# The low-bit test of the feed-forward weights on VectorE instead of ScalarE, two pieces at a time

### What does this kernel compute?

```python
for i in range(N_LAYER):                      # 4 layers
    residual = h if residual is None else h + residual
    h = mamba_mixer(rmsnorm(residual, norm_w[i]), ...)
...
# in the mixer, a recurrence over the 1024 tokens:
dA = jnp.exp(dt_t[..., None] * A)
h = dA * h + (dt_t * u_t)[..., None] * B_t[:, None, :]
y_t = jnp.einsum('ben,bn->be', h, C_t)
...
# feed-forward; _tlin(x, w, s) is einsum('bsi,oi->bso', x, w) * s, w holds -1, 0 and 1
h = jax.nn.silu(_tlin(h, w1_w, w1_s)) * _tlin(h, w2_w, w2_s)
h = jax.nn.gelu(_tlin(h, h1_w, h1_s), approximate=False)
h = jax.nn.gelu(_tlin(h, h2_w, h2_s), approximate=False)
return _tlin(h, w3_w, w3_s)
```

### What was edited?

The test leaves ScalarE (an Abs over one piece with its sum) and becomes an operation of VectorE over two pieces: their low halves are added, and the operation's accumulated result is the maximum of these sums. The 11 pieces make 6 operations, the last of which takes piece 10 twice. They stand at places 2, 3.5, 5.5, 7.5, 8.5 and 10.5 of the stage; those on ScalarE stood at 1.75 to 12.5. The semaphore low_made counts 6 in place of 11, so a buffer is refilled once its pair is done, and TensorE sums 6 columns.

```diff
--- before.py
+++ after.py
@@ -8,7 +8,7 @@
 F32 = mybir.dt.float32
 F32R = mybir.dt.float32r
 I32 = mybir.dt.int32
-I16 = mybir.dt.int16
+U16 = mybir.dt.uint16
 
 P = 128
 CORES = 8
@@ -49,6 +49,7 @@
 BUFFERS = 5
 
 PIECES = (2 * DIM * HIDDEN + 2 * HIDDEN * HIDDEN + HIDDEN * DIM) // (DIM * HIDDEN)
+PAIRS = (PIECES + 1) // 2
 STAGES = LAYERS * HALVES
 STATE_ONLY = STAGES - HALVES
 
@@ -86,10 +87,9 @@
     "states": {"squares": 3, "normalise": 3, "hnT": 3.5, "x0": 4.75, "x1": 4.75, "x2": 6.75, "x3": 7, "conv0": 7.25,
                "conv1": 7.75, "silu": 8, "xdb": 8, "dt0": 9.75, "dt1": 9.75, "dt2": 9.75, "dt3": 9.75, "exp0": 9.75,
                "exp1": 10, "ln0": 11, "ln1": 11, "dtT0": 12, "dtT1": 12.75, "dtT2": 22.75, "dtT3": 26.5},
-    "last": {"low0": 1.75, "squares": 3, "low1": 3, "low2": 3.75, "low3": 3.75, "normalise": 4.75, "low4": 5,
-             "hnT": 6.25, "low5": 6.25, "x0": 7.25, "x1": 7.25, "x2": 7.75, "low6": 8, "x3": 8.25, "conv0": 8.5,
-             "low7": 8.75, "conv1": 9.5, "silu": 10, "low8": 10.5, "low9": 10.5, "xdb": 11.25, "dt0": 12, "dt1": 12,
-             "dt2": 12, "dt3": 12, "exp0": 12, "ln0": 12, "z0": 12.25, "low10": 12.5, "exp1": 12.75, "ln1": 13.25,
+    "last": {"squares": 3, "normalise": 4.75, "hnT": 6.25, "x0": 7.25, "x1": 7.25, "x2": 7.75, "x3": 8.25,
+             "conv0": 8.5, "conv1": 9.5, "silu": 10, "xdb": 11.25, "dt0": 12, "dt1": 12,
+             "dt2": 12, "dt3": 12, "exp0": 12, "ln0": 12, "z0": 12.25, "exp1": 12.75, "ln1": 13.25,
              "z1": 14, "skip0": 14, "dtT0": 14.75, "skip1": 15, "skip2": 15.25, "skip3": 15.25, "z2": 15.75,
              "dtT1": 17.25, "z3": 17.5, "dtT2": 22.5, "dtT3": 26.5},
     "first": {"z0": 16.5, "z1": 16.5, "ln1": 17.25, "skip1": 17.75, "z2": 18.25, "dtT1": 18.5, "dtT2": 18.75,
@@ -103,7 +103,7 @@
     "states": {"convolve": 7.25, "rest0": 11.25, "rest1": 11.25, "sum0": 12.5, "sum1": 12.5, "dtu0": 12.5,
                "dtu1": 12.5, "dtu2": 12.5, "dtu3": 12.5, "behind0": 12.5, "behind1": 12.5, "behind2": 12.5,
                "behind3": 12.5},
-    "last": {"convolve": 9.75, "rest0": 12.5, "sum0": 12.75, "rest1": 13.5, "sum1": 13.5, "dtu0": 13.5, "dtu1": 14,
+    "last": {"low0": 2, "low1": 3.5, "low2": 5.5, "low3": 7.5, "low4": 8.5, "low5": 10.5, "convolve": 9.75, "rest0": 12.5, "sum0": 12.75, "rest1": 13.5, "sum1": 13.5, "dtu0": 13.5, "dtu1": 14,
              "exact": 15.25, "dtu2": 15.75, "dtu3": 15.75},
     "first": {"diagonals0": 1, "diagonals1": 1.75, "rest1": 17.25, "sum1": 17.5, "dtu1": 17.5, "dtu2": 17.75,
               "dtu3": 18.5},
@@ -309,7 +309,7 @@
             vec, alog = late.sb("vec", [P, V_ALL]), late.sb("alog", [P, EC * STATES])
             aexp, aneg = late.sb("aexp", [P, EC * STATES]), late.sb("aneg", [P, EC * STATES])
             zeros, tail = late.sb("zeros", [P, EC, TAPS - 1]), late.sb("tail", [P, EC, TAPS - 1])
-            ln_one, ones, low_sum = late.sb("ln_one", [P, 1]), late.sb("ones", [P, 1]), late.sb("low_sum", [P, PIECES])
+            ln_one, ones, low_sum = late.sb("ln_one", [P, 1]), late.sb("ones", [P, 1]), late.sb("low_sum", [P, PAIRS])
             hlast = late.sb("hlast", [P, EC * STATES])
         with ExitStack() as place:
             late = Tiles(nc, place)
@@ -392,7 +392,7 @@
             return flat(c_all[i % RING])[:, 0:piece]
 
         def low_halves(i):
-            return raw_piece(i).bitcast(I16).rearrange("p (n b) -> p n b", b=2)[:, :, 0]
+            return raw_piece(i).bitcast(U16).rearrange("p (n b) -> p n b", b=2)[:, :, 0]
 
         def read_exact(engine):
             engine.wait_ge(exact_made, 1)
@@ -566,7 +566,7 @@
                     if i < RING:
                         await_product(sp, last_output(STATE_ONLY - 1), STEPS - NG + i)
                     else:
-                        sp.wait_ge(low_made, i - RING + 1)
+                        sp.wait_ge(low_made, (i - RING) // 2 + 1)
                     sp.dma_start(raw_piece(i).rearrange("p (c o) -> p c o", o=pieces[i].shape[2]),
                                  pieces[i]).then_inc(raw_loaded[i % RING], 16)
 
@@ -597,7 +597,7 @@
                 if v > 0:
                     await_product(sp, last_output(v - 1), STEPS - NG + g)
                 if v == STATE_ONLY + 1:
-                    sp.wait_ge(low_made, len(pieces))
+                    sp.wait_ge(low_made, PAIRS)
                 row = STATES + g * GROUP
                 sp.dma_start(*spread(c_all[g], bc_rows[v % 2][row:row + GROUP, :])).then_inc(c_loaded[g], 16)
 
@@ -724,9 +724,9 @@
 
             def sum_low_bits():
                 pe.wait_ge(ones_made, 1)
-                pe.wait_ge(low_made, len(pieces))
-                for n in range(len(pieces)):
-                    i = pe.matmul(ysum[1][0:1, 0:1], low_sum[:, n:n + 1], ones[:], start=(n == 0), stop=(n == len(pieces) - 1))
+                pe.wait_ge(low_made, PAIRS)
+                for n in range(PAIRS):
+                    i = pe.matmul(ysum[1][0:1, 0:1], low_sum[:, n:n + 1], ones[:], start=(n == 0), stop=(n == PAIRS - 1))
                 i.then_inc(low_all_made, 1)
 
 
@@ -926,11 +926,6 @@
 
         @block.scalar
         def _(act):
-            def note_low_halves(i):
-
-                act.wait_ge(raw_loaded[i % RING], 16 * (i // RING + 1))
-                act.activation(low_halves(i), low_halves(i), ACT.Abs, accum_out=low_sum[:, i:i + 1]).then_inc(low_made, 1)
-
             def square_sums(v):
                 if v < HALVES:
                     act.wait_ge(y_made, NT * (v + 1))
@@ -1141,9 +1136,6 @@
                 act.activation(yg[:, c % 2, :], ysum[c % 2][:], ACT.Copy).then_inc(yg_made, 1)
 
             def around(u, at):
-                for i in range(len(pieces)):
-                    if u == STATE_ONLY and at == SCALAR_AT["last"][f"low{i}"]:
-                        note_low_halves(i)
                 for c in range(EC):
                     for w in finished(SCALAR_AT, f"y{c}", u, at):
                         take_sums(w, c)
@@ -1267,6 +1259,15 @@
                     dve.tensor_scalar(r[h][:, t, :], r[h][:, t, :], mom[:, t, 0:1], rstd[:, t:t + 1],
                                       ALU.subtract, ALU.mult).then_inc(y_made, 1)
 
+            def note_low_halves(n):
+
+                pair = [2 * n, min(2 * n + 1, len(pieces) - 1)]
+                for i in pair:
+                    dve.wait_ge(raw_loaded[i % RING], 16 * (i // RING + 1))
+                a, b = (low_halves(i) for i in pair)
+                dve.tensor_tensor_reduce(out=raw_piece(pair[0]), in0=a, in1=b, scale=1.0, scalar=0.0, op0=ALU.add, op1=ALU.max,
+                                         accum_out=low_sum[:, n:n + 1]).then_inc(low_made, 1)
+
             def note_exact():
                 dve.wait_ge(low_all_made, 1)
                 dve.tensor_scalar(exact_sb[:], ysum[1][0:1, 0:1], 0.0, None, ALU.is_equal).then_inc(exact_made, 1)
@@ -1422,6 +1423,9 @@
                 for i in range(2):
                     for w in finished(VECTOR_AT, f"residual{i}", u, at):
                         add_residual(dve, w, i)
+                for n in range(PAIRS):
+                    if u == STATE_ONLY and at == VECTOR_AT["last"][f"low{n}"]:
+                        note_low_halves(n)
                 if u == STATE_ONLY and at == VECTOR_AT["last"]["exact"]:
                     note_exact()
                 for v in prepared(VECTOR_AT, "convolve", u, at):
```

### Where does the old version spend its time?

How to read it: one execution, slowest core, us unless ns; L and a number is a source line. 1 busy time by engine, 2 the same in 40 slices (tenths; PEclk the granted TensorE clock), 3 DMA queues, 4 the chain that set the end, 5 groups by cost and what they waited for, 6 DMA issues and landing times. The chain is left out here.

```text
span 1112.0 us, 16914 instructions; the slowest of 8 cores (1106.4 to 1112.0 us)
## 1 busy us (share of the span) xinstructions
PE 982.3 (88%) x6224; PEld 792.3 (71%) x6224; DVE 846.9 (76%) x936; ACT 806.6 (73%) x1536; POOL 556.4 (50%) x191
## 2 busy tenths in 40 slices
PE   5879989998999899998999899994869769889997
PEld 2467678867787688757887679764755348788886
DVE  3797699877978598869988698869954579985414
ACT  5876986788857985888858887685498998932532
POOL 1066557754676377643865477543731017890000
PEclk9899999998999899998999899986989889999999
DMA  6700137002520337002600336001663163086000
GB/s 176 189 4 1 4 77 234 1 4 40 145 83 1 28 93 212 1 4 39 214 15 1 46 112 175 2 3 39 191 226 114 22 149 117 6 251 189 1 1 20
DMA packets 66131, 89.84 MB, mean 81 GB/s; under 512 B 46400, under 2 KB 52800, under 8 KB 59264
## 3 DMA queue, kind: packets, MB, share of 16 engines
q1 hardware_dynamic: 62384, 77.20, 26.4%
q0 software_dynamic: 3664, 11.53, 3.5%
HBM read 85.58 MB, written 3.26 MB: 80 GB/s over the span
## 5 line engine op out<-in xcount | busy, mean ns | idle before, releaser
L1507 POOL TENSOR_TENSOR hx<-hx,c_all 128x2048 f32<-128x2048 f32 x84 | 381.9, 4549 | 101.1 <-DVE hx L1373 97.3
L807 PEld LDWEIGHTS bank<-diag_b,dtuT 128*128 128x128 f32 x2048 | 263.9, 209 | 52.3 <-issue 48.7
L807 PE MATMUL bank<-diag_b,dtuT 128*128 128x128 f32 x2048 | 271.8, 294 | 32.8 <-DVE hlast L1365 17.5
L1373 DVE TENSOR_TENSOR_SCAN hx<-hx,hlast,bank 128x512 f32<-128x512 f32 x192 | 230.8, 1262 | 51.1 <-PE bank L807 40.9
L1494 POOL TENSOR_TENSOR hx<-dtu,b_all 128x2048 f32<-128x2048 f32 x31 | 141.3, 4557 | 244.2 <-DVE hx L1401 96.0
L776 PE MATMUL bank<-ident,hx 128*128 128x128 f32 x1792 | 220.3, 277 | 17.5 <-POOL hx L1507 17.5
L776 PEld LDWEIGHTS bank<-ident,hx 128*128 128x128 f32 x1792 | 203.6, 143 | 31.8 <-POOL hx L1507 23.3
L1129 ACT ACTIVATE hx<-dt,aneg 128x512 f32<-128x512 f32 x336 | 213.6, 711 | 0.1
L1373 DVE TENSOR_TENSOR_SCAN hx<-hx,bank 128x512 f32<-128x512 f32 x144 | 165.0, 1202 | 52.5 <-PE bank L807 38.7
L1077 ACT ACTIVATE scaled<-dtuT,b_columns 128x128 f32<-128x128 f32 x448 | 133.8, 390 | 0.2
L1129 ACT ACTIVATE bank<-dt,aneg 128x512 f32<-128x512 f32 x112 | 74.7, 685 | 29.6 <-DVE hx L1373 29.6
(11 more groups left out here) (150 smaller groups left out, 1281.6 us busy)
## 6 DMA issues: line engine op xcount, KB each, us to landing
c_all<-bc_rows SPq DMA_DIRECT2D x28, 1024.0 KB, 11.5
diag_b<-diag_rows SPq DMA_DIRECT2D x14, 1024.0 KB, 7.1
b_all<-bc_rows SPq DMA_DIRECT2D x8, 1024.0 KB, 16.7
c_all<-h_dram SPq DMA_DIRECT2D x8, 1024.0 KB, 6.1
h_True<-h_dram POOLq DMA_DIRECT2D x2, 4096.0 KB, 21.9
win<-w_in_dram SPq DMA_DIRECT2D x4, 1024.0 KB, 12.0
c_all<-w_dram SPq DMA_DIRECT2D x3, 1024.0 KB, 10.3
w_True<-w_dram POOLq DMA_DIRECT2D x3, 1024.0 KB, 15.2
```

The lines of the kernel that those rows point to most:

```text
L807: i = pe.matmul(to, dtuT[:, t, c * P:(c + 1) * P], diag_b[DIAG_GROUPS.index(g)][:, n * NT + t, :], start=True, stop=True)
L1373: dve.tensor_tensor_scan(buf[:, n, :], buf[:, n, :], slot[n][:], start, ALU.mult, ALU.add).then_inc(scan_done, 1)
L1507: pool.tensor_tensor(buffer(u, k)[:], buffer(u, k)[:], c_all[g][:], ALU.mult).then_inc(hc_pool, 1)
```

### How long did it take before?

| what | value |
| --- | --- |
| time, median of 3 | 1114.34 us (1114.28 to 1115.02) |
| profiled execution, span of the slowest core | 1112.0 us (cores 1106.4 to 1112.0 us) |
| PE busy | 982.3 us, 88% |
| DVE busy | 846.9 us, 76% |
| ACT busy | 806.6 us, 73% |
| POOL busy | 556.4 us, 50% |
| granted TensorE clock, dies 0 and 1 | 0.943, 0.947 |

### Did it help?

Change in run time: -0.68%.

The changed kernel took 1106.84 us (median), the kernel before 1114.68 us beside it: a ratio of 0.9932 with a 95% interval of 0.9918 to 0.9946, so it is faster by 0.54 to 0.82%, some 7.8 us by the medians and 7.6 us by the ratio. Some executions are disturbed and take longer: the medians in this text are over all runs of a kernel, while the ratios and their intervals leave disturbed runs out, here one of the changed kernel at 1127.24 us, without which its median is 1106.65 us. The profiled execution spans 1104.9 us on its slowest core (1098.9 to 1104.9 us), and the dies' granted clocks are 0.946 and 0.944, level with those of before. The profile before is of core 1 and the one after of core 0; VectorE's first reduce of the states-only stage starts at 797.10 us in the one and at 795.75 us in the other.

The account below looks back on a forecast made before the run. The prediction took ScalarE to set the pace for long stretches of the states-only stage. Ended waits of 10.7 us less some 4 us given back net about 7 us: 1114.3 less 7 is 1107.3 us, range 1101 to 1113 us.

Parts of the forecast that it names:

- One test on VectorE costs 2.6 to 3.0 us, six cost 16 to 18: States-only stage: six operations added on VectorE, 16 to 18 us in all, about what VectorE idles behind ScalarE.
- Without the test ahead of hnT: At 841.44 us: TensorE starts its transposes and products without the 2.12 us wait.
- Two tests around 850 to 870 us: Two removed ScalarE tests stood between decays for which VectorE waits; credited with 3 us.
- Two tests ahead of xdb: Sums of xdb end at 874.5 us, TensorE waited until 877.70; removing the tests ahead was credited with 3.19 us.
- One test ahead of the second softplus: At 890 us: one more ScalarE test removed, about 2.4 us gained.
- VectorE's first two operations: First two pairs, before scans that free TensorE's banks; VectorE has little free before 823 us, some 4 us given back.
- The way to the other side: States-only stage: VectorE's in-order queue becomes the bottleneck, 16 to 18 us added outweigh saved waits; about 1119 us, slower 0.07.

### Why was the prediction right?

It said 1107.3 us, faster, in 1101 to 1113 us; measured were 1106.84 us, where the kernel before took 1114.68 us. The main cause of the gain is that ScalarE no longer stands ahead of the decays and of the next stage's preparation: with its 27 us of work put back, as passes over a buffer that is not needed then, and all else as changed, the kernel took 1117.29 us and nothing of the gain was left. Two pairs of the stage's 16 steps carry it (timed on VectorE from the first multiply-and-sum of a step to that of another, in the median core): steps 6-7, which went from 15.1 to 10.1 us, and steps 10-11, from 11.5 to 7.6 us; smaller pieces lie in steps 8-9 and behind. The balance is 12.1 us from ScalarE's relief, measured with VectorE's tests cut to 2 elements (1103.3 us, a ratio of 0.9891 to the kernel before), less 4.6 us for VectorE's tests, the difference between that ratio and the changed kernel's 0.9932; the medians give 11.3 less 3.5 us. The prediction had 10.7 less 4 us. The mechanism and the sum were right, but that the time came out within 0.5 us is partly luck: the relief and what VectorE gives back were, by the ratios, both somewhat larger than forecast (1.4 and 0.6 us), and these errors partly cancel.

- *One test on VectorE costs 2.6 to 3.0 us, six cost 16 to 18.* Slightly too dear. Five of them took 2.28 us or 2.29 us and one 3.57 us, 15.0 us in all. The nearest row, VectorE's 128x2048 products at a mean of 2610 ns, was itself a mean over one long product of 3.59 us and three of 2.29 us.
- *Without the test ahead of hnT, TensorE saves a wait of 2.12 us.* Right in kind, undersized. ScalarE made hnT at 836.18 in place of 840.62 us, TensorE's wait went, and its next four projection matmuls took 1.96 us in place of 3.58 us: 3.58 us is the lower of the clock's two levels, 1.2 GHz, where 1.96 us is near 2.4 GHz. Before, the two windows of 10 us in 830 to 850 us had a granted clock of 0.75 and 0.83, after 0.86 and 1.00. The wait and the faster matmuls make 3.7 us; steps 6-7 became 5.0 us shorter, and VectorE's own wait for TensorE's injected terms in them fell from 6.40 to 2.18 us.
- *Two tests around 850 to 870 us hold decays that VectorE waits for, worth 3 us.* Steps 8-9 became 2.1 us shorter. One of VectorE's tests lies in them; with it cut to 2 elements they are 3.1 us shorter, as forecast, so the missing microsecond is VectorE's own.
- *Two tests ahead of xdb hold TensorE 3.19 us.* The wait fell to 0.68 us. On the profiled core most of it was lost again: the 32 matmuls before it took 6.70 us in place of 3.81 us, at a granted clock of 0.66 in 860:870 after a wait of 2.86 us. On another core of the same execution the same matmuls, after a wait of 2.85 us, took 3.81 us. Three of the eight cores had the slow ones, and on these three steps 10-11 take 9.5 us, on the other five 7.6 us. Before, one core had them too (6.74 us), and its steps 10-11 took 11.5 us like those of the others: there the slow matmuls only used up the wait for ScalarE (0.68 in place of 3.19 us). With the wait gone the clock's fall costs time.
- *One test ahead of the second softplus, 2.4 us.* From the copy of xdb to VectorE's part of the second softplus it was 20.3 us and is 17.9 us on the profiled core: right. Together with the step above it stands against steps 10 to 13, which went from 38.3 to 32.9 us in the sum of the medians, 5.4 us where 5.6 us were forecast; on the profiled core they still took 36.3 us.
- *VectorE's first two operations give back about 4 us, as it has few free microseconds before 823 us.* Steps 0-5 grew from 35.8 to 39.9 us, and with the tests cut to 2 elements they take 35.1 us: right in size, but three operations lie in these steps, not two. Before 823 us VectorE did have 7.7 us idle in the kernel before, 7.2 us of them in waits for TensorE's output product; in the changed kernel it still waited 4.87 us there, ahead of its first test. What the prediction did not see is that VectorE and GpSimd also collide there, as shown below.
- *The way to the other side: VectorE becomes the bottleneck, and what it adds outweighs the waits that go.* It did become the full engine of the first steps (9.96 of 10 us in 820:830), but with only six operations that stayed local. With one piece in each operation, so eleven of them at the same six places, the kernel took 1122.91 us, and the rival would have been right.

The collision, in the changed kernel, VectorE first and GpSimd second:

```profile
819.08 2.28 DVE L1268 CUSTOM_DVE_ANT_0 c_all<-c_all 128x2048 f32<-128x2048 uint16 x1
...
821.30 0.74 DVE L1366 CUSTOM_DVE_ANT_0 hx<-bank,hx 128x511 f32<-128x511 f32 x1
...
823.98 3.90 DVE L1347 TENSOR_TENSOR hx<-dtu,scaled 128x2048 f32<-128x2048 f32 x1
...
831.38 0.75 DVE L1366 CUSTOM_DVE_ANT_0 hx<-bank,hx 128x511 f32<-128x511 f32 x1 [1.36 <-ACT bank L1121]
...
842.13 2.29 DVE L1268 CUSTOM_DVE_ANT_0 c_all<-c_all 128x2048 f32<-128x2048 uint16 x1
...
847.40 3.57 DVE L1268 CUSTOM_DVE_ANT_0 c_all<-c_all 128x2048 f32<-128x2048 uint16 x1
```

```profile
819.34 6.40 POOL L1498 TENSOR_TENSOR hx<-dtu,b_all 128x2048 f32<-128x2048 f32 x1 [12.71 <-DVE hlast L1366]
825.70 2.25 POOL L1515 TENSOR_TENSOR msq<-sq,eps 128x4 f32<-128x4 f32 x1
...
842.38 6.44 POOL L1498 TENSOR_TENSOR hx<-dtu,b_all 128x2048 f32<-128x2048 f32 x1 [13.36 <-DVE hlast L1366]
```

The test at 819.08 holds GpSimd's product to 821.3; VectorE's product, begun at 823.98, waits for GpSimd to end at 825.7 and then holds GpSimd's small operation. The test at 842.13 holds GpSimd's next product, and the test at 847.40 then waits 1.3 us for that to end. The two long operations take VectorE 2.9 us more than at 2.29 us each, and it waits 1.36 us at 831.38 for ScalarE, which had waited 5.0 us for GpSimd. The short reduce at 821.30, one of whose operands is in PSUM (a bank), runs beside GpSimd at its usual 0.74 us. The Trainium skill, "SBUF — State Buffer", section "SBUF: two separate sides", states this: the port pair that VectorE and GpSimd share is an exclusive lock, taken for a whole instruction by a VectorE operation with both inputs in SBUF when GpSimd's reads SBUF too. The trace agrees with that rule: 3.57 us for the test that found GpSimd's product under way, 2.28 or 2.29 us for the others. How much of what the tests cost is due to collisions and how much to their own time was not separated in the changed kernel. In the kernel with eleven tests two of them found GpSimd's product waiting ahead of them and took 6.58 and 6.59 us; with their two places a quarter of a step earlier it took 1115.71 in place of 1122.91 us, and these two tests 2.29 us.

The collision was there to be read before the change. VectorE's long product of 3.59 us met GpSimd's in the kernel before, which ended at 801.22 us, 2.15 us ahead of its own end:

```profile
799.78 3.59 DVE L1346 TENSOR_TENSOR hx<-dtu,scaled 128x2048 f32<-128x2048 f32 x1
```

```profile
796.69 4.53 POOL L1507 TENSOR_TENSOR hx<-hx,c_all 128x2048 f32<-128x2048 f32 x1 [0.15 <-DVE hx L1373]
```

### What carries over to other kernels?

When work moves from a full engine to a less busy one, price both halves apart: what goes is worth only the waits that end on the old engine, what comes costs most where the new engine has no idle time, and here the halves added up (12.1 less 4.6 us by the ratios). A wait that goes can also have hidden a slow clock: the same slow matmuls cost nothing before and 1.9 us of steps 10-11 after. Pairing the operands so that one operation does two pieces was what kept the move a gain: with one piece in each operation the same move made the kernel 8 us slower than before at the same places, and 2 us slower where it met GpSimd less. Before placing a VectorE operation with both inputs in SBUF, look at where GpSimd's operations start, and put it so that they don't meet.

### What did the runs show of the hardware?

- A VectorE reduce over two SBUF operands of 128x2048 uint16, at a stride of two, took 2.28 to 2.29 us, as a 128x2048 f32 product did. Beside GpSimd's product it took up to 6.59 us, and GpSimd's product 6.39 us in place of 4.5 us. Back-to-back VectorE operations did not keep GpSimd out: by the durations its product, recorded from 824.75 us, ran between the work of the test of 824.50 and that of the test of 826.71.
- ScalarE's Abs with a sum over 2048 16-bit numbers took 2487 ns on the weights and 2487 ns on another buffer; beside it VectorE's tests took 2504 ns on average, and 2501 ns without it.
- The same 32 matmuls after nearly the same wait (2.86 and 2.85 us) took 6.70 us on one core and 3.81 us on another of one execution.
